# A GpSimd that waits for its own pieces: masked keys and low halves in a two-attention, two-mix block

## The diff under test

GpSimd gets an `Order` of its own, the helper that VectorE and ScalarE have already: the instruction raises a semaphore, and the engine waits until it stands at the new count. It is put behind the first of the two pieces of `km`, the first of the two of `kql`, and the first three of the four of `pl`. The last piece of each step is as before, and the next step doesn't wait for it. That is one wait in each of the 256 `km` steps, one in each of the 256 `kql` steps and three in each of the 320 `pl` steps.

```diff
+        pool_order = sem("pool_order")
...
                 def _(pool):
+                    order = Order(pool, pool_order)
...
                     def mask_keys(kt, g):
                         for j in range(0, GR, 2):
                             ins = nc.gpsimd.tensor_tensor(km[...], ka4[...], head_rows[...], ALU.mult)
+                            if j == 0:
+                                order.done(ins)
                         ins.then_inc(a_masked if kt == 3 else a_keys, 1)
...
                             for j in range(2):
                                 s = slice(256 * j, 256 * j + 256)
                                 ins = nc.gpsimd.tensor_tensor(kql[...], raw[...], kqh[...], ALU.subtract)
+                                if j == 0:
+                                    order.done(ins)
                             ins.then_inc(b_nlo, 1)
...
                             for j in range(4):
                                 s = slice(256 * j, 256 * j + 256)
                                 ins = nc.gpsimd.tensor_tensor(pl[...], pf[...], ph[...], ALU.subtract)
+                                if j < 3:
+                                    order.done(ins)
                             ins.then_inc(b_plo, 1)
```

## What the kernel has to compute

```python
x = L0_attn_a_x                                    # (16, 512, 128)
x = x + _L0_attn_a_ref(_layernorm(x), Wqkv, Wproj) # window + stride mask, 16 heads of 8
x = x + _L0_ffn_ref(_layernorm(x), W_r, W_k, W_v, mu_r, mu_k)
x = x + _L0_attn_b_ref(_layernorm(x), norm_g, norm_b, Wq, Wkv, q_scale, k_scale, null_kv, Wout)
x = x + _L0_ffn_ref(_layernorm(x), W_r, W_k, W_v, mu_r, mu_k)

# _L0_attn_b_ref, the core
q = _l2norm(q) * q_scale
k = _l2norm(k) * k_scale
sim = einsum('bhid,bhjd->bhij', q, k) * 8.0 + slopes * bias   # bias: minus the distance
sim = where(causal, -neg, sim)
out = einsum('bhij,bhjd->bhid', softmax(sim), v)
```

## The kernel as it stood

| | |
|---|---|
| median of 3 runs | 2687.88 us (2686.08 to 2690.68) |
| profiled execution, its own time / its span | 2687.76 us / 2686.0 us |
| granted TensorE clock, mean | 0.971 of full speed |
| busy: TensorE / VectorE / ScalarE / GpSimd | 93% / 73% / 65% / 55% |
| chain that ended last, by engine | PE 70%, DVE 14%, POOL 10%, ACT 3% |
| of it POOL `km` (L853) | 8% |
| POOL `pl` (L899): 1280 pieces | 818.6 us busy, 671 ns each |
| POOL `km` (L853): 512 pieces | 302.5 us busy, 622 ns each |
| POOL `kql` (L887): 512 pieces | 333.0 us busy, 684 ns each |
| TensorE idle ahead of `peaks_a` (L943), ended by POOL `km` | 7.8 us in 15 waits |

### Its profile

How to read it: one execution, slowest core, us unless ns; L and a number is a source line. 1 busy time by engine, 2 the same in 40 slices (tenths; PEclk the granted TensorE clock), 3 DMA queues, 4 the chain that set the end, 5 groups by cost and what they waited for, 6 DMA issues and landing times.

```text
span 2686.0 us, 84556 instructions
## 1 busy us (share of the span) xinstructions
PE 2507.0 (93%) x34932; PEld 1626.1 (61%) x34932; DVE 1964.2 (73%) x4280; ACT 1754.1 (65%) x2775; POOL 1471.4 (55%) x2448
## 2 busy tenths in 40 slices
PE   2769999999999999999999999999999999999977
PEld 0335757657575765757566575756657575665746
DVE  6358595977869587695958769596886959688572
ACT  1246757667675766768577676867767686776755
POOL 3024737556473755647375663746566374656455
PEclk9779999999999999999999999999999999999988
DMA  1000000000000000000000000000000000000000
GB/s 43 1 5 2 7 5 6 6 2 6 6 7 5 7 6 2 6 6 7 5 6 2 6 6 6 7 5 7 2 6 6 6 7 5 6 2 6 2 5 6
DMA packets 20567, 16.42 MB, mean 6 GB/s; under 512 B 1856, under 2 KB 19936, under 8 KB 20064
## 3 DMA queue, kind: packets, MB, share of 16 engines
q1 hardware_dynamic: 20192, 11.02, 1.4%
HBM read 6.82 MB, written 4.19 MB: 4 GB/s over the span
## 4 chain that ended last, share of the span: by engine, by line
PE 70%; DVE 14%; POOL 10%; ACT 3%; issue 2%; DVEq 0%
PE scores_b L1192 11%; POOL km L853 8%; PE out_a L1001 5%; PE scores_a L979 4%; PE peaks_a L943 4%; PE scores_a L982 3%; PE peaks_b L1258 3%; PE scores_b L542 3%; PE peaks_a L947 3%; PE peaks_b L1153 3%; PE scores_b L544 2%; PE scores_b L543 2%; DVE scratch L1619 2%; PE out_b L1224 2%; DVE tops L1638 2%
## 5 line engine op out<-in xcount | busy, mean ns | idle before, releaser
L899 POOL TENSOR_TENSOR pl<-scratch,ph 128x256 f16<-128x256 f32 x1280 | 818.6, 671 | 286.6 <-ACT ph L537 285.9
L853 POOL TENSOR_TENSOR km<-front_space,head_rows 96x256 f16<-96x256 f16 x512 | 302.5, 622 | 503.8 <-PE scores_a L982 378.4
L887 POOL TENSOR_TENSOR kql<-scratch,kqh 128x256 f16<-128x256 f32 x512 | 333.0, 684 | 394.2 <-ACT kqh L537 394.2
L1416 ACT ACTIVATE scratch<-scores_b 128x1024 f32<-128x1024 f32 x320 | 326.7, 1021 | 118.4 <-PE scores_b L1202 99.5
L1638 DVE TENSOR_REDUCE tops<-peaks_b 128x2 f32<-128x1024 f32 (+2 forms) x384 | 320.9, 864 | 77.5 <-PE peaks_b L1162 74.2
L1339 ACT ACTIVATE front_space<-scores_a 128x512 f32<-128x512 f32 x448 | 265.2, 592 | 162.9 <-PE scores_a L982 161.5
L1483 DVE TENSOR_REDUCE amin<-peaks_a 128x2 f32<-128x512 f32 (+1 forms) x448 | 307.0, 685 | 63.5 <-PE peaks_a L947 62.1
L537 ACT ACTIVATE ph<-scratch 128x1024 f16<-128x1024 f32 x320 | 338.0, 1056 | 17.2 <-PE out_b L1226 13.8
L1224 PE MATMUL out_b<-vbh,ph 128*128 128x65 f16 x2560 | 285.7, 194 | 0.0
L1226 PE MATMUL out_b<-vbh,pl 128*128 128x65 f16 x2560 | 285.1, 194 | 0.0
L1225 PE MATMUL out_b<-vbl,ph 128*128 128x64 f16 x2560 | 284.7, 193 | 0.0
(11 more groups left out here) (319 smaller groups left out, 6707.4 us busy)
## 6 DMA issues: line engine op xcount, KB each, us to landing
x_in<-in_L_attn_a_x SPq DMA_DIRECT2D x16, 256.0 KB, 2.9
out<-x_b SPq DMA_DIRECT2D x16, 256.0 KB, 2.3
kqh<-in_L_attn_b_Wkv SPq DMA_DIRECT2D x1, 1024.0 KB, 4.8
scratch<-in_L_attn_b_Wq SPq DMA_DIRECT2D x1, 512.0 KB
wout<-in_L_attn_b_Wout SPq DMA_DIRECT2D x1, 512.0 KB
scratch<-in_L_attn_a_Wqkv SPq DMA_DIRECT2D x1, 192.0 KB
nv_sb<-in_L_attn_b_null_kv SPq DMA_DIRECT2D x12, 4.0 KB
wproj<-in_L_attn_a_Wproj SPq DMA_DIRECT2D x1, 64.0 KB
```

What stands on the lines that cost most here:

```text
L853: ins = nc.gpsimd.tensor_tensor(km[0:ROWS, kt % 3, g * GR + j:g * GR + j + 2, :], ka4[0:ROWS, g, kt * P:(kt + 1) * P].unsqueeze(1).broadca ...
L887: ins = nc.gpsimd.tensor_tensor(kql[:, a % 8 // 4, pair_of(a), s], raw[:, a % 8, s], kqh[:, a % 8 // 4, pair_of(a), s], ALU.subtract)
L899: ins = nc.gpsimd.tensor_tensor(pl[:, f % RING, s], pf[:, f % 3, s], ph[:, f % RING, s], ALU.subtract)
L1416: act.activation(pf[:, f % 3, :], Z1[:], ACT.Exp).then_inc(b_exp, 1)
```

## Expected

TensorE (busy 93%) sets the pace, without slack behind GpSimd's masked keys. Fifteen waits of some 85 ns make 1.3 us per sequence, 20 us over 16, other waits little or nothing: 2709 us, range 2694 to 2727, slower 0.80.

## On the chip

The kernel now needs 1.5% more time.

The changed kernel takes 2729.19 us (2726.59 to 2735.37, four runs) against 2689.05 us beside it: ratio 1.0154, 95% interval 1.0133 to 1.0175, some 40 us slower. The profiled execution took 2727.16 us, with a span of 2725.4 us and a mean granted clock of 0.975, which is not lower than the 0.971 of before. The forecast was 2709 us with 2727 us as the upper end of its range, so the direction was right and the size was half of what came.

What follows compares the result with a forecast made beforehand.

Steps and rivals of the forecast that it cites:

- where it hurts: GpSimd's masked-key and low-half pieces before TensorE's peaks: TensorE has no slack (7.8 us idle in 15 waits), any lengthening passes through.
- where it doesn't: Waits beside the scores and in normalized q and k: GpSimd idles between steps there, so nothing or a few us.
- the price of one wait: GpSimd's masked-key stretch: some 85 ns per wait, 60 gap plus 25 lost overlap; fifteen waits, 20 us over 16 sequences.
- the way out through VectorE: VectorE's scaling ahead of the masked keys: gaps let it in sooner, up to 4 x 0.25 us per sequence, 16 us; 2692 us.
- one dear case: The fifteen waits in GpSimd's masked-key stretch at perhaps 150 ns each for a tensor operation: 36 us.

## Afterwards

### Why the prediction was right in direction and too small

**The main cause.** The change makes GpSimd wait 1472 times for its own pieces, and most of the loss, 28 of the 40 us, comes from the waits in one stretch per sequence: the 24 masked-key pieces at the start of the sparse attention with four low-half pieces between them, behind which TensorE's peaks begin. The stretch grew from 16.66 to 18.40 us, 27.8 us over 16 sequences. With the waits of its 12 key steps alone (192 of the 1472) the kernel took 2709.69 us, 21 us more than before; with those of the last two low-half fills alone (96 waits, half of them inside the stretch) 2695.18 us, 8 us more.

**Right: where it hurts.** The prediction said that TensorE has no slack behind the masked keys, since it idled there in nearly every sequence, if only for half a microsecond. So it was: its wait there went from 7.8 to 33.4 us. A wait of 0.5 us looks like nothing in a profile of 2686 us, but it says that the work before it ends last, and then every addition passes through.

**Right: where it doesn't.** The prediction let the waits elsewhere cost nothing or a few us. Of the 20 low-half steps of a sequence, one for each fill of scores, with 27 waits in those of fills 9 to 17 the kernel took 1.0003 of its time before, with 27 in fills 0 to 8 0.9995, and with 20 in q, k and the keys of the fourth tile 1.0004, all within their intervals of no change. The prediction's reason, that GpSimd idles there, was only part of it: with the whole change GpSimd had no pause in fills 0 to 8, and their waits still cost nothing that could be measured. And it missed one place, the low halves of fill 18, beside which VectorE does work that the masked keys wait for.

**Too small: the price of one wait.** This is the mis-sized term of the sum. The prediction took 85 ns, 60 for the gap between a piece and the next and 25 for the overlap of neighbours that is lost; it was 116 ns, 70 for the gap and the rest, some 45, for the overlap. The gap, read from memsets in the setup, each awaited before the next, was nearly right. The overlap was read wrongly: the mean piece (622 ns) less the mean distance of eighteen starts (596 ns). Both hold a long piece, of up to 1062 ns, which hides part of the overlap. Six pieces without one take 3.46 us in all; with the median of 609 ns for the last, the five distances are 0.57 us each, and the overlap is 0.04 us. Fifteen waits at 116 ns are 1.74 us and 28 us over all sequences, in place of the 20 us of the forecast; that is some 8 of the 20 us by which it fell short.

The Trainium skill, page "GPSIMD Engine Reference", section "Instruction dispatch", says that completion holds back only who waits on an instruction's semaphore, and that each of GpSimd's cores begins the next instruction as soon as its own share of the last is done. The trace agrees: unawaited pieces start 0.57 us apart though one lasts 0.61 us, and a wait puts them 0.07 us apart from end to start.

**Wrong: the way out through VectorE.** The sum put VectorE's scalings at nothing, and the prediction's strongest way to a smaller loss was that gaps between GpSimd's pieces would let VectorE's scalings through sooner, 16 us to the good. The opposite came. Ahead of the masked keys four scalings run beside four low-half pieces, and they took 2.51 us for 2.21 us, the median one 754 ns for 699. Their ends show that VectorE goes at GpSimd's pace there. Before the change the four pieces ended at 1268.88 us (1266.25 + 2.63) and the four scalings at 1268.96 (1266.75 + 2.21); after it at 1288.31 (1285.38 + 2.93) and at 1288.38 (1285.87 + 2.51). In both the scalings end 0.07 to 0.08 us behind the pieces, so when the pieces are spread out the scalings are too, and 0.30 us per sequence, 4.8 us in all, comes on top. The run with waits in the last two fills alone has the same 2.51 us; with waits in the front keys alone it was 2.25 us. The Trainium skill, page "Trainium Architecture — The Big Picture", section "What this means for kernel authors", calls the port that VectorE and GpSimd share an exclusive lock and not a split of bandwidth. The trace fits that: the same scaling takes 347 ns where most of it falls into a pause of GpSimd and 699 ns beside its pieces. A doubling would fit a split too, and no run here parts the two.

**What is left.** 28 us in the stretch and 5 us in the scalings make 33 of the 40 us. The shortest sequence of the changed kernel is 2.26 us longer than that of before, 36 us in all, so 3 to 4 us more lie in small delays that were not traced one by one. The last 4 us are the difference between shortest and mean sequence (0.99 us before, 1.25 us after). It lies in stretches of some three microseconds in which TensorE's granted clock was 0.50. They became fewer, not more (13 in twelve sequences before, 10 after), and the mean granted clock did not fall (0.971 and 0.975). But before most of them cost 0.7 to 1.0 us, since TensorE idled less in those sequences (some 3.4 us in place of 3.9), and after the change most cost 1.4 to 1.6 us, half of them at a new place, behind the longer wait for the masked keys. With the front keys' waits alone there were only 6, and with those of the last two low-half fills alone 6. That is how the traces explain that the parts, run alone, add up to 29 us and the whole to 40. It was read in one trace of each kernel and not isolated by a run. An expected 8 us for the low halves of q and k, taken from a single local delay in the changed kernel's trace, did not come either: without those waits the kernel took 2728.21 us, the same as with them.

**The range.** Its upper end of 2727 us held one dear case (150 ns a wait, 36 us; no measured row stood behind the 150) and hardly room for a second loss beside it. The wait stayed under that, at 116 ns, and still the time passed the upper end: the cost of a wait, a slowed neighbour and what the slow stretches of the clock cost all went the same way.

### What to carry to other kernels

Count waits by place, not by number: 192 waits in the stretch that ends last cost 21 us, 432 where the engine has a pause cost nothing that could be measured (1.0003 of the time before). A short wait of the limiting engine that comes back in every round marks a place without slack, and every addition ahead of it is multiplied by the rounds. Price overlap on GpSimd by distances between starts in a run without disturbed pieces, since its durations stayed the same (622 and 623 ns) while the work took longer.

### What the hardware showed that was not expected

- Gaps between GpSimd's pieces didn't free VectorE: its scalings beside them went from 699 to 754 ns in the median and kept ending 0.07 to 0.08 us behind the last piece.
- TensorE's granted clock falls to 0.50 for some three microseconds in most sequences (13 times in twelve) of the kernel before, though TensorE is busy all through the stretch (5.87 of 5.87 us), behind a row of very small products for the null keys (128x4, 0.16 us each). The same work took 1.4 us more than in a sequence in which the clock stayed at 1.00, with the same small products ahead of it.
- What such a stretch costs depends on its place: 0.7 to 1.0 us where TensorE's idle time in the sequence gives some of it back, 1.4 to 1.6 us elsewhere. In the changed kernel 5 of 10 stand directly behind a wait of some 2.1 us. Fewer of them, at a higher mean clock, came with a longer time.
